# Image 1 of a convolution's input made by VectorE, and TensorE's order of the first two images, in a fused chain of four convolution blocks

**Profile.** The page is one execution under the profiler, slowest core; times in us unless marked ns, Lnnn a source line. Parts: engine busy times, 40 slices in busy tenths (PEclk is TensorE's granted clock), DMA queues, the critical chain, the costliest instruction groups (busy, mean ns, idle before and its releaser), DMA issues.

```text
span 163.7 us, 2908 instructions
## 1 busy us (share of the span) xinstructions
PE 147.1 (90%) x1094; PEld 72.5 (44%) x1094; DVE 110.9 (68%) x264; ACT 89.7 (55%) x147; POOL 56.9 (35%) x107
## 2 busy tenths in 40 slices
PE   7988999999999999999999997999699999999500
PEld 2253432323232422322347754784277647899300
DVE  2386599997699997999815454688860776515880
ACT  3346375757558876568706008992662433672480
POOL 6018999999999700000004000000190000000270
PEclk9999999999999999999999999999999999999975
DMA  3694000000000000000000000000000000000007
GB/s 97 130 326 195 4 0 2 0 2 0 0 6 0 0 0 0 0 4 0 0 0 0 0 2 4 0 0 0 0 0 4 0 0 4 4 4 2 0 6 252
DMA packets 1886, 4.29 MB, mean 26 GB/s; under 512 B 208, under 2 KB 592, under 8 KB 1744
## 3 DMA queue, kind: packets, MB, share of 16 engines
q1 hardware_dynamic: 1728, 3.98, 7.5%
q10 hardware_dynamic: 144, 0.13, 0.3%
HBM read 3.06 MB, written 1.05 MB: 25 GB/s over the span
## 4 chain that ended last, share of the span: by engine, by line
PE 65%; DVE 16%; issue 8%; ACT 5%; DMA 2%; ACTq 0%; DVEq 0%
PE ps L405 13%; PE ps L375 12%; PE ps L364 11%; PE ps L418 11%; DVE nmax L924 5%; PE ps L519 3%; DVE dz L832 3%; PE ps L570 2%; DMA wbc<-wa 2%; ACT box_t L616 2%; PE ps L460 2%; PE ps L338 2%; PE ps L327 2%; PE ps L579 2%; PE ps L421 1%
## 5 line engine op out<-in xcount | busy, mean ns | idle before, releaser
L616 ACT ACTIVATE probs<-ps,nmax 128x1024 f32<-128x1024 f32 x32 | 35.7, 1115 | 27.2 <-DVE nmax L924 26.7
L924 DVE TENSOR_REDUCE nmax<-ps 128x1 f32<-128x1024 f32 x32 | 39.0, 1220 | 6.5 <-PE ps L364 6.2
L375 PE MATMUL ps<-probs,dz 128*64 128x512 f32 x128 | 32.8, 615 | 1.1 <-DVE dz L832 0.9
L364 PE MATMUL ps<-c,b 64*128 64x512 f32 x128 | 32.0, 613 | 0.5 <-ACT probs L616 0.5
L405 PE MATMUL ps<-img,wq 128*128 128x512 f32 x84 | 23.7, 422 | 2.7 <-ACT img L616 1.7
L405 PEld LDWEIGHTS ps<-img,wq 128*128 128x128 f32 x84 | 14.9, 189 | 12.5 <-issue 5.4
L418 PE MATMUL ps<-img,wq 64*128 64x512 f32 x72 | 19.4, 414 | 0.2
L421 PE MATMUL ps<-img,wq 64*128 64x512 f32 x72 | 19.5, 415 | 0.0
L364 PEld LDWEIGHTS ps<-c,b 64*128 64x128 f32 x128 | 11.0, 186 | 18.3 <-issue 9.3
L375 PEld LDWEIGHTS ps<-probs,dz 128*64 128x64 f32 x128 | 6.5, 135 | 24.6 <-DVE dz L832 12.4
L839 DVE TENSOR_TENSOR img<-y,img 128x512 fp32r<-128x512 f32 x12 | 8.9, 739 | 9.8 <-ACT y L616 9.8
(11 more groups left out here) (152 smaller groups left out, 201.9 us busy)
## 6 DMA issues: line engine op xcount, KB each, us to landing
wraw<-wconv SPq DMA_DIRECT2D x1, 1152.0 KB, 8.8
xd<-x SPq DMA_DIRECT2D x4, 256.0 KB, 5.5
out<-box_t SPq DMA_DIRECT2D x4, 256.0 KB, 2.8
consts<-cst SPq DMA_DIRECT2D x1, 327.0 KB, 5.8
wdd<-wa SPq DMA_DIRECT2D x1, 192.0 KB, 2.4
parm<-par SPq DMA_DIRECT2D x1, 163.0 KB, 2.4
wbc<-wa ACTq DMA_DIRECT2D x1, 131.0 KB, 3.8
```

The costliest lines, as they stand in the source:

```text
L364: last = mm(o[:, 512 * p:512 * p + 512], b32[across, b % 2, j], c32[across, b % 2, :], start=True, stop=True)
L375: last = mm(y[64 * p:64 * p + 64, :], dz[:, g % 4, :], probs[:, g % 3, 512 * p:512 * p + 512], start=False, stop=t == JT - 1)
L616: return nc.scalar.activation(o, i, f, **kw)
L924: V.tensor_reduce(nmax[:, i:i + 1], slot(("S", i)), AX.X, ALU.min).then_inc(max_ready, 1)
```

**Old kernel.**

| | us |
|---|---|
| median of three runs | 166.61 |
| lowest and highest of them | 165.84 and 166.64 |
| profiled execution, whole | 165.47 |
| profiled execution, span of its instructions | 163.7 |

**Computes.**

```python
def batchnorm(x, gamma, beta):
    mean = jnp.mean(x, axis=(0, 2, 3), keepdims=True)
    var = jnp.var(x, axis=(0, 2, 3), keepdims=True)
    xhat = (x - mean) * jax.lax.rsqrt(var + BN_EPS)
    return gamma[None, :, None, None] * xhat + beta[None, :, None, None]
residual = x
out = conv3x3_decomposed(x, lsq_quantize(w1, alpha1))
out = jax.nn.relu(batchnorm(out, gamma1, beta1))
out = conv3x3_decomposed(out, lsq_quantize(w2, alpha2))
out = batchnorm(out, gamma2, beta2)
out = jax.nn.relu(out + residual)
```

**Patch.** Image 1 of convolution 1's input is made by VectorE alone, in three instructions: scale and bias from PSUM into `y2`, the maximum with zero into the rounded part, and maximum and subtraction in one into the remainder. It has semaphores of its own, `hi_own` and `lo_own`; `split` and `split_count` give the semaphore and count for a part, and the counts of the parts that come after are one lower. ScalarE does images 0, 2 and 3. VectorE does image 1 first and then the remainders of images 0, 2 and 3. TensorE takes the rounded part of image 0, then both parts of image 1, then the remainder of image 0, then image 2 as before.

```diff
+        hi_own, lo_own = sem("hi_own"), sem("lo_own")
+        def split(k, b):
+            return (hi_own, lo_own) if (k, b) == (1, 1) else (hi_done, lo_done)
+        def split_count(k, b):
+            if (k, b) == (1, 1):
+                return 1
+            return NB * k + b + 1 - (k > 1 or (k == 1 and b > 1))
...
-                    pe.wait_ge((hi_done, lo_done)[part], NB * k + b + 1)
+                    pe.wait_ge(split(k, b)[part], split_count(k, b))
...
-            for b in range(NB - 1):
-                convolve(1, b)
+            main_taps(1, 0, 0)
+            main_taps(1, 1, 0)
+            main_taps(1, 1, 1)
+            main_taps(1, 0, 1)
+            convolve(1, 2)
             finish(1)
...
             act.wait_ge(bn_ready[0], 2)
-            for b in range(NB):
+            for b in (0, 2, 3):
                 image_out(1, b, ps[:, BANKS[0][b], :], ACT.Relu, bias=bn_b[:, 0:1], scale=bn_a[:, 0:1])
...
             def low_part(k, b):
-                dve.wait_ge(hi_done, NB * k + b + 1)
-                dve.wait_ge(gen[k], b + 1)
+                dve.wait_ge(hi_done, split_count(k, b))
+                dve.wait_ge(gen[k], b if k == 1 and b > 0 else b + 1)
                 V.tensor_tensor(image(1, b), as_rows(y_of[k][:, b, :]), image(0, b).bitcast(F32), ALU.subtract)\
                     .then_inc(lo_done, 1)
...
             normalisation(0)
-            for b in range(NB):
+            def input_by_vector(b):
+                v = y2[:, b, :]
+                link(V.tensor_scalar(v, ps[:, BANKS[0][b], :], bn_a[:, 0:1], bn_b[:, 0:1], ALU.mult, ALU.add))
+                V.tensor_scalar(image(0, b), as_rows(v), 0.0, None, ALU.max).then_inc(hi_own, 1)
+                dve.wait_ge(hi_own, 1)
+                V.scalar_tensor_tensor(image(1, b), as_rows(v), 0.0, image(0, b).bitcast(F32), ALU.max, ALU.subtract)\
+                    .then_inc(lo_own, 1)
+            input_by_vector(1)
+            for b in (0, 2, 3):
                 low_part(1, b)
```

**Effect.** Faster: a run takes 0.51% less time than it did.

The changed kernel takes 165.88 us in the median of 22 runs, the kernel before beside it 166.51 us. The ratio is 0.9949, with a 95% interval of 0.9929 to 0.9968. Every ratio here compares the faster runs of the two kernels alone, without those more than 1.5% above the fastest of their kernel, and so is not the quotient of the medians given beside it (0.9962 here). Two further measurements, each beside its own runs of the kernel before, gave 0.998 (0.9946 to 1.0013) and 0.9957 (0.9918 to 0.9996). The trace's 0.67 us would be 0.9960, which lies in all three intervals.

The account below looks back on a forecast made before the run. The prediction took TensorE's waits for image 0's parts in the second convolution as the bound; closing the second hole starts the eighteenth matmul 0.67 us earlier, and 166.61 less 0.67 gives 165.94, say 165.9 us, range 165.0 to 166.6.

Parts of the forecast that it names:

- The bound: Second 3x3 convolution's start: TensorE stands 0.78 us for image 0's rounded part, then 0.44 us for its remainder.
- TensorE's sum: Second convolution: eighteen matmuls without a hole, the last starting at 103.85 and not 104.52; gain 0.67 us.
- The time: Whole kernel: 0.67 us off the 166.61 us median of the runs shown, say 165.9 us.
- ScalarE: Second convolution: two of eight activations go; images 2 and 3 move up two places, 1.33 us.
- VectorE's first operation: Image 1's scale and bias out of PSUM, 128x512 f32: 0.70 us, range 0.69 to 0.75.
- VectorE's second and third operation: Image 1's maximum into the padded image, 0.43 us; then maximum and subtraction in one, 0.69 us.
- What is late next: Statistics after the second convolution: VectorE is the cover; the fourth's wait for TensorE grows from 0.37 to about 0.9 us.
- Rival B: VectorE and ScalarE start on PSUM together; ScalarE held by 0.70 us, no change, 166.6 us; chance 0.09.
- Rival C: VectorE's chain in the second convolution stretched, 0.57 us more per instruction; 0.44 us slower, 167.05 us; chance 0.06.

Follow-up runs that it names:

- the run with VectorE 1.9 us longer: Changed kernel plus three 128x512 additions that nobody reads on VectorE ahead of convolution 2's weights; ratio to before 1.0019 (0.9973 to 1.0066).
- With GpSimd at work: Changed kernel plus four 128x512 scalings that nobody reads on GpSimd, started with VectorE's image 1 work; first matmul to side taps 4.84 us, one run.
- each half of the change alone: TensorE's new order on the kernel before: ratio 1.0045; changed kernel with TensorE's old order, VectorE still making image 1: ratio 1.0044.
- the run with the order alone: Kernel before with only TensorE's new order, ScalarE still making image 1; 167.26 us, ratio to before 1.0045 (1.000 to 1.009).

**Why the prediction was right.**

- **The bound.** Right. The hole ahead of the fourth matmul was the wait for image 0's remainder, and closing it is what the change does.
- **TensorE's sum.** Right: 0.67 us forecast, 5.27 - 4.60 = 0.67 in the stretch, 0.70 to the end of the span. The stretch from first matmul to side taps was forecast at 4.6 us, and it took 4.60. Two terms of the sum were a little off and cancel. The second of the fifteen matmuls starts 0.35 us after the first and not 0.32, so a restart costs 0.10 us and the pitch is 3.18 / 13 = 0.245 us and not 0.247. And a hole that costs its idle time and 0.07 us would cost 0.51 us, not 0.67: the row's 0.44 us count from the end of the third matmul, which takes 0.41 us where the next would have started after 0.245. TensorE's fourth start was 0.60 us late, and 0.10 of restart make 0.70, which the two other profiles of the changed kernel show (4.57 us). The sum held since it went by starts. In the trace of before:

```profile
100.14 0.41 PE L405 MATMUL ps<-img,wq 128*128 128x512 f32 x1
101.33 0.41 PE L405 MATMUL ps<-img,wq 128*128 128x512 f32 x1
```

- **The time.** That 165.9 us is the median measured, 165.88, is partly luck: it was taken off a median of three runs, 166.61, where 22 runs gave 166.51, the runs of one kernel scatter by more than the gain, and the ratio of 0.9949 says 0.85 us and not 0.67.
- **ScalarE.** Right: images 2 and 3 came up by two places, and image 3's remainder ended 4.92 us after the start (104.39 + 0.69 - 100.16), 4.94 forecast.
- **VectorE's first operation** was mis-sized: 0.81 us, outside the 0.69 to 0.75 that I gave as ends. The step that failed was to take the two nearest rows as ends when neither had two per-partition operands. The earlier trace rows had the pattern in them: 0.690 us without such an operand, 0.744 with one. It cost nothing, since TensorE came to the rounded part of image 1 0.47 us after it was written (101.44 to 101.91); remainder 0 came 2.61 us after the start and not 2.51, and its turn was at 3.2.
- **VectorE's second and third operation.** Right: 0.43 and 0.69. The three take 1.93 us together, against 1.82 forecast. The 1.58 us estimated from the Trainium skill, "VectorE: DVE Perf Modes", was further off.
- **What is late next.** Right, and shown by the run with VectorE 1.9 us longer: the cover was 1.03 us, about 0.9 forecast, and without it the gain is gone.
- **Rival B** (two readers of PSUM): ScalarE's activation keeps its 0.78 us beside VectorE's, and VectorE's operation without per-partition operands takes the 0.69 of one reader.
- **Rival C**: the mechanism is there, its price was too high. With GpSimd at work the stretch takes 0.24 to 0.27 us more, not 1.1. I had taken the longest subtraction of the attention for each instruction; they grew by 0.29 to 0.42 us, and the maximum, which came ahead of GpSimd's scaling, was not held at all.

**What to carry to other kernels.**

When an engine waits for a chain across two others, give it another piece to work on, but make sure that the piece is early and that the consumer takes it in that order: here each half of the change alone was slower than no change in the traces. Try the order by itself first: with both rounded parts ahead of both remainders it gave 0.17 of the 0.67 us without any work moved, in one profile. Then look for the engine that takes over as the last one, and for work of a third engine that falls into the new place of the critical operation: in the third convolution over half of the gain was lost to a scaling on GpSimd that could as well run later.

**What the runs showed of the hardware.**

A per-partition operand of a VectorE instruction over 128x512 costs about 0.06 us out of PSUM: 0.69 us with none, 0.744 with one (another operation, line 1010 of the kernel before) and 0.81 with two. ScalarE's end reaches TensorE after 0.14 us at the first part and after 0.05 to 0.06 us at the second (101.92 to 101.97 in the run with the order alone, where ScalarE's second part is the row 101.14 + 0.78); why the first is longer the runs do not tell. GpSimd's scaling and a VectorE instruction with two SBUF inputs draw each other out: 0.69 to between 0.98 and 1.11 us on VectorE, and GpSimd's 0.62 us, ahead of them, to 0.94. VectorE's maximum from SBUF to SBUF, with one input, drew a scaling out as well, to 0.88 us. The one held up ended 0.53 to 0.55 us after the other's end on VectorE and 0.47 to 0.49 us after it on GpSimd.
